# Rows by head, then token, in the queries, scores and sums of the second layer's attention

**Trace summary.** How to read it: one execution, slowest core, us unless ns; L and a number is a source line. 1 busy time by engine, 2 the same in 40 slices (tenths; PEclk the granted TensorE clock), 3 DMA queues, 4 the chain that set the end, 5 groups by cost and what they waited for, 6 DMA issues and landing times. The chain is left out here.

```text
span 1749.3 us, 36355 instructions
## 1 busy us (share of the span) xinstructions
PE 1590.5 (91%) x14184; PEld 1298.5 (74%) x14184; DVE 1109.2 (63%) x2577; ACT 957.7 (55%) x1574; POOL 506.2 (29%) x498
## 2 busy tenths in 40 slices
PE   4899999977998898798999999976889999999977
PEld 3788888866885466686788888855668888888866
DVE  6777777745447653546677667745466676666645
ACT  3566666644544443542666666644345667655643
POOL 2222222205547520352222222004443233332012
PEclk9999999997999899899999999977999999999968
DMA  4111111005520112231111111003111111100020
GB/s 153 41 42 42 41 41 41 2 2 169 161 70 12 43 54 91 67 86 51 52 52 53 52 52 52 2 25 108 35 36 37 37 37 37 37 1 1 2 64 29
DMA packets 40480, 87.99 MB, mean 50 GB/s; under 512 B 7720, under 2 KB 28248, under 8 KB 37112
## 3 DMA queue, kind: packets, MB, share of 16 engines
q1 hardware_dynamic: 38120, 78.96, 14.2%
q0 software_dynamic: 2192, 6.72, 1.4%
HBM read 85.20 MB, written 0.46 MB: 49 GB/s over the span
## 5 line engine op out<-in xcount | busy, mean ns | idle before, releaser
L268 POOL TENSOR_TENSOR C<-area,C 128x750 fp32r<-128x750 f32 x96 | 173.9, 1831 | 363.8 <-ACT C L1182 363.8
L1238 ACT ACTIVATE area<-P 125x448 f32<-125x448 f32 x384 | 204.0, 542 | 98.0 <-PE P L708 96.4
L620 PE MATMUL P<-C,ws 128*128 128x500 f32 x864 | 216.9, 400 | 13.2 <-POOL C L268 12.6
L620 PEld LDWEIGHTS P<-C,ws 128*128 128x128 f32 x864 | 159.0, 191 | 49.3 <-issue 20.1
L1731 DVE COPY area<-P 125x448 f32<-125x448 f32 x192 | 119.6, 623 | 101.8 <-PE P L708 101.2
L620 PE MATMUL P<-ws,C 128*125 128x256 f32 x1152 | 145.9, 284 | 3.0 <-DVE flags L1586 1.8
L620 PEld LDWEIGHTS P<-ws,C 128*125 128x125 f32 x1152 | 138.3, 186 | 11.7 <-issue 7.5
L726 PE MATMUL P<-area,v 125*32 125x112 f32 x4608 | 143.3, 265 | 2.1 <-ACT hT L1249 2.1
L687 PE MATMUL P<-K,Qm 32*112 32x500 f32 x1728 | 137.6, 415 | 7.6 <-DVE v L1680 4.1
L726 PEld LDWEIGHTS P<-area,v 125*32 125x32 f32 x4608 | 107.2, 111 | 42.8 <-issue 16.8
L1680 DVE COPY v<-P 125x512 f32<-125x512 f32 x144 | 94.0, 686 | 46.9 <-PE P L726 24.4
(11 more groups left out here) (294 smaller groups left out, 3140.5 us busy)
## 6 DMA issues: line engine op xcount, KB each, us to landing
area<-in_ctxT SPq DMA_DIRECT2D x24, 1500.0 KB, 6.6
wu<-in_up SPq DMA_DIRECT2D x37, 256.0 KB, 3.1
wu<-in_up SPq DMA_DIRECT2D x36, 192.0 KB, 3.0
maskf<-in_mask SPq DMA_DIRECT2D x16, 328.1 KB
wd<-in_down SPq DMA_DIRECT2D x37, 128.0 KB, 2.1
win<-in_wo SPq DMA_DIRECT2D x4, 512.0 KB, 4.2
wd<-in_down SPq DMA_DIRECT2D x18, 96.0 KB, 2.0
maskraw<-in_mask SPq DMA_DIRECT2D x8, 187.5 KB
```

Source lines behind the costliest of these rows:

```text
L268: nc.gpsimd.tensor_tensor(C[:, 1, o, c0:c0 + NCTX // 2], ctxT[:, o, c0:c0 + NCTX // 2], C[:, 0, o, c0:c0 + NCTX // 2].bitcast(F32), ALU.su ...
L620: ins = nc.tensor.matmul(out, w(wi, k), x(xi, k), start=first and j == 0, stop=last and j == 2)
L1238: nc.scalar.activation(PT[0:CT, p % 2, g, 0:4 * PR], P[TURN[g]][0:CT, 0:4 * PR], ACT.Copy).then_inc(sem("pt_act"), 1)
```

**Old kernel.**

- median of 3 runs: 1747.86 us
- lowest, highest: 1744.43, 1750.6 us
- profiled execution: its own time: 1751.14 us
- profiled execution: span: 1749.3 us
- mean granted TensorE clock: 0.947
- TensorE busy: 1590.5 us, 91%
- VectorE busy: 1109.2 us, 63%
- ScalarE busy: 957.7 us, 55%
- GpSimd busy: 506.2 us, 29%

**Task.**

```python
kv_c = kv @ W_kvc                       # 64 wide
q_c = q @ W_dq                          # 96 wide
q_nope = (q_c @ W_uq).reshape(b, lq, H, HD)      # H = 16 heads
q_rope = _rope((q_c @ W_qr).reshape(b, lq, H, R), lq)
k_nope = (kv_c @ W_uk).reshape(b, lk, H, HD)
v      = (kv_c @ W_uv).reshape(b, lk, H, HD)
k_rope = _rope(kv_c @ W_kr, lk)
scores = (einsum(q_nope, k_nope) + einsum(q_rope, k_rope)) * scale
good   = (k_ids <= seg_id) & (k_ids >= seg_id - 8)
attn   = softmax(where(good, scores, NEG))
out    = einsum(attn, v).reshape(b, lq, H * HD) @ W_o
```

**Change tried.** Inside a group of eight tokens the 128 rows are now ordered by head, then token. `qeff` becomes 64 groups by 16 heads by 8 tokens, so that a head's write has runs of eight neighbouring words, 128 words apart, where it had single words 16 apart. The weights of the score matmul stay 128 neighbouring words. `blk` is brought to the new order in two transposes by TensorE, with a reordering copy by ScalarE between them and a plain copy behind them. The first transpose stands behind the compression of the queries, the second behind the second head. The copies of the sums read runs of eight words of PSUM where they read words 16 apart.

```diff
-        qeff = area[:, 0:8192].rearrange("p (b q h) -> p b q h", b=NB, h=16)
+        qeff = area[:, 0:8192].rearrange("p (n h t) -> p n h t", n=NB * 8, h=16)
...
 # GpSimd, head loop
-                    dst = qeff[64:128, :, :, hh]
-                    G_.tensor_tensor(dst, dst, rope2[hh % 4].rearrange("p (b q) -> p b q", b=NB), ALU.add).then_inc(sem("qr_added"), 1)
+                    dst = qeff[64:128, :, hh, :]
+                    G_.tensor_tensor(dst, dst, rope2[hh % 4].rearrange("p (n t) -> p n t", t=GT), ALU.add).then_inc(sem("qr_added"), 1)
...
 # TensorE, ahead of the heads
-                last.then_inc(sem("pre1_psum"), 1)
+                pe.wait_ge(sem("w1_in"), 16 * 17)
+                nc.tensor.transpose(P[7][0:GW, 128:256], blk, ident[:, :]).then_inc(sem("pre1_psum"), 1)
...
-                        last = nc.tensor.matmul(P[3][:, GW * g:GW * g + GW], qeff[:, b, GT * g:GT * g + GT, :].rearrange("p q h -> p (q h)"),
+                        last = nc.tensor.matmul(P[3][:, GW * g:GW * g + GW], qeff[:, 8 * b + g, :, :].rearrange("p h t -> p (h t)"),
...
 # TensorE, head loop, behind head(hh)
+                    if hh == 1:
+                        pe.wait_ge(sem("blk_turned"), 1)
+                        pe.wait_ge(sem("wuvo_ready"), 1)
+                        nc.tensor.transpose(P[3][:, 0:GW], qT[0:GW, 0, 0:128], ident[0:GW, 0:GW]).then_inc(sem("blk_psum"), 1)
+                    if hh == 7:
+                        pe.wait_ge(sem("blk_sb"), 1)
...
 # ScalarE
+                nc.scalar.activation(qT[0:GW, 0, 0:128].rearrange("p (h t) -> p t h", t=GT),
+                                     P[7][0:GW, 128:256].rearrange("p (t h) -> p t h", t=GT), ACT.Copy).then_inc(sem("blk_turned"), 1)
...
-                            src = P[6 + j][64 * e:64 * e + 64, 0:128 * m].rearrange("p (t h x) -> p h t x", h=8, x=2)[:, :, :, e]
-                            last = nc.scalar.activation(ocT[64 * e:64 * e + 64, :, b * QP + GT * 4 * j:b * QP + GT * 4 * j + GT * m], src, ACT.Copy)
+                            src = P[6 + j][64 * e:64 * e + 64, 0:128 * m].rearrange("p (t h x q) -> p h x t q", h=8, x=2, q=GT)[:, :, e, :, :]
+                            last = nc.scalar.activation(ocT[64 * e:64 * e + 64, :, b * QP + GT * 4 * j:b * QP + GT * 4 * j + GT * m].rearrange("p h (t q) -> p h t q", q=GT),
+                                                        src, ACT.Copy)
...
-                    nc.scalar.activation(qeff[0:64, :, :, hh], P[4 + 2 * (hh % 2)][0:64, :].rearrange("p (b q) -> p b q", b=NB),
+                    nc.scalar.activation(qeff[0:64, :, hh, :], P[4 + 2 * (hh % 2)][0:64, :].rearrange("p (n t) -> p n t", t=GT),
                                          ACT.Copy).then_inc(sem("qn_taken"), 1)
+                    if hh == 1:
+                        act.wait_ge(sem("blk_psum"), 1)
+                        nc.scalar.activation(blk, P[3][:, 0:GW], ACT.Copy).then_inc(sem("blk_sb"), 1)
...
 # VectorE, head loop
-                    V.tensor_tensor(qeff[64:128, :, :, hh], b8(P[4 + 2 * (hh % 2)][64:128, :]), b8(cosq[64:128, :]), ALU.mult)
+                    V.tensor_tensor(qeff[64:128, :, hh, :], by8(P[4 + 2 * (hh % 2)][64:128, :]), by8(cosq[64:128, :]), ALU.mult)
                     V.tensor_tensor(rope2[hh % 4], P[5 + 2 * (hh % 2)][0:64, :], sinq[0:64, :], ALU.mult).then_inc(sem("qr_taken"), 1)
...
+                dve.wait_ge(sem("blk_sb"), 1)
                 maxima1(0)
```

More of the change, by code:

```diff
@@ L1999, in window @@
                 by72 = lambda y: y.rearrange("p (g n) -> p g n", g=NG)
-                b8 = lambda y: y.rearrange("p (b q) -> p b q", b=NB)
+                by8 = lambda y: y.rearrange("p (n t) -> p n t", t=GT)
                 steps1 = [0]
```

**After the run.** The kernel now needs 0.53% less time.

The changed kernel takes 1739.67 us (median of 22 runs, 1733.38 to 1747.17), the kernel before 1749.45 us (22 runs, 1740.81 to 1754.75): a ratio of 0.9947, 95% interval [0.9934, 0.996], so 0.5% faster. The profiled execution of the changed kernel is its fastest run: 1733.38 us, a span of 1731.6 us and a mean clock of 0.957. The difference of the two profiled spans (17.7 us) is therefore larger than that of the medians (9.8 us).

The account below looks back on a forecast made before the run. VectorE was taken to bound the early query heads and TensorE at clock 0.50 the later ones. Gains of 2.6 + 0.7 = 3.3 us less 0.5 us for the mask gave about -2.8 us: 1744.8 us, 8 in 10 between 1738 and 1750.

Parts of the forecast that it names:

- the likeliest case: Whole kernel: a net gain of about 2.8 us, a time within 0.3% of the kernel before; chance 0.57.
- luck with the clock: Later heads of the query stage: no fall of TensorE's clock would give some 6 us more; no chance of its own.
- The price of a strided write: Query writes per head: runs of eight save about 0.37 us on VectorE, 0.35 us on GpSimd, rather more on ScalarE.
- ScalarE off the path: Query heads: ScalarE's write saves rather more than 0.37 us per head, but the summed gain counts nothing for it.
- TensorE's gap and the low clock would stay: Later query heads: the gap (1.55 us of work in 4 us) stays, TensorE at clock 0.50 binds, shorter writes hide.
- The direct gain, 3.3 us: Query stage: 2.6 us from some seven early heads, plus 0.7 us from the last head's write and add.
- VectorE setting the pace: Early query heads, TensorE at full clock: VectorE's 1.06 + 0.68 = 1.74 us per head bounds, giving 7 x 0.37 = 2.6 us.
- The cost of the mask's turn, 0.5 us: Two small transposes and two small copies added for the mask, the first transpose ahead of the first head: 0.5 us charged.
- The sums' copies: Copies of the sums to the output layout: as many elements moved as before, off the path, no gain counted.
- The strongest way to a slower kernel: Gather's landing and GpSimd's adds stall VectorE longer, TensorE's gap grows, more heads at clock 0.50: about 1752 us; slower 0.11.

**Why the range held and the size of the gain did not.**

**Main cause.** The change made the kernel 9.8 us faster (1749.45 to 1739.67 us, ratio 0.9947) by what it does to VectorE's write and GpSimd's add of the query's rotary half. With those two alone put back to words 16 apart, the kernel took 1751.08 us beside 1748.55 us of the kernel before (ratio 1.0005): the whole gain was gone. With ScalarE's write alone put back it took 1741.2 us (0.995). With the new layout of the queries in the kernel before and nothing else it took 1738.77 us beside 1748.76 us (0.9948). In the profiles the larger part of the gain comes by way of TensorE: the kernel before has two stands of it in the middle of the head loop, 1.76 and 2.45 us, with its clock at 0.50 for some 13 us from between them on, and the changed kernel's profile has neither.

The predicted time was 1744.8 us with a range of 1738 to 1750 us; the measured one lies in it. But the likeliest case was a gain of 2.8 us, within 0.3%, and it was 9.8 us, 0.5%. The range held because it left room for luck with the clock, not because the sum was right. (From 1747.86 us a gain of 2.8 gives 1745.1 us, not 1744.8; this changes nothing.)

**The price of a strided write: right.** The forecast was 0.37 us less per head on VectorE, 0.35 on GpSimd, more on ScalarE. Measured: 1056 to 695 ns, so 0.36; 1621 to 1328 ns, so 0.29 (0.25 in the other half of the adds); 1036 to 592 ns, so 0.44. The Trainium skill, "SBUF — State Buffer", section "Door 1: The DMA port swizzle", says that neighbouring accesses run at full rate only if at least two fall on one 16-byte line. The traces of VectorE and ScalarE agree: words 64 bytes apart took 1.06 us for 512 elements, runs of eight words 0.70 us.

**ScalarE off the path: right.** It saved most per head and its write alone changed nothing measurable.

**The failed step: that TensorE's gap and the low clock would stay.** The prediction saw the gap in the kernel before, where TensorE worked 1.55 us in 4 us, and the 3.95 us multiply-add of VectorE beside GpSimd's adds, but took both as fixed and put their going down as luck worth some 6 us. They were the larger part. In the changed kernel that multiply-add took 0.81 us, TensorE's idle time in the head loop fell from 7.3 to 1.9 us, and its busy time from 43.2 to 36.2 us for the same matmuls and one more, as the granted clock went from 0.83 to 1.00. Of the 12.5 us that the profiled loop lost, 5.5 are idle time and 7.0 are work at full clock, 2.4 GHz, in place of 1.2 GHz. Some of the latter is chance: the first 4 us of the loop ran at clock 0.59 in the kernel before, at 0.60 with the layout alone, and at 1.00 in the changed kernel.

A pair of traces without that chance is the changed kernel and the one with VectorE's and GpSimd's accesses put back: both start the loop at full clock, and GpSimd waits 2.28 and 2.29 us for the gather. Their loops took 38.10 and 47.74 us. Of the difference, 1.7 us had built up when GpSimd's first add behind the gather began (23.6 against 25.3 us after the loop's start), 3.8 us came from there to the matmuls that need the multiply-add (4.4 against 8.2 us), and 4.2 us behind them (10.1 against 14.2 us), where the clock was at 0.50 for some 7 us and the last wait for GpSimd took 2.44 instead of 1.73 us.

The prediction also put the fall of the clock behind the wrong stand. In the kernel before the clock was down by 576.0 us, ahead of TensorE's stand for the multiply-add (577.5 to 579.9 us) and behind the 1.76 us for which it had stood for VectorE, as VectorE had for GpSimd and GpSimd for the gather. With VectorE's and GpSimd's accesses put back it held through the same first stand (1.74 us) and fell just after the second had begun. With the layout alone VectorE waited 3.1 us and TensorE 1.26 us, the multiply-add took 0.75 us, and the clock did not fall until the loop was over. So the two stands belong together, and these traces do not say what each costs alone.

The kernel before with six sine buffers instead of four, so that VectorE need not stand for GpSimd while it waits for the gather, has neither stand: its multiply-add took 0.73 us, its loop 42.78 us instead of 50.57 us, and it ran 1743.32 us beside 1748.76 us with all writes strided (ratio 0.9971, interval 0.9952 to 0.9989). That is 5.4 us, with no shorter write in it.

The runs, and not only the profiles, point at the clock. Its mean over all runs is 0.9490 in the kernel before and 0.9483 with both accesses put back, against 0.9526 in the changed kernel and 0.9522 with the layout alone and with six buffers. Among the runs of one kernel a mean clock higher by 0.001 goes with a time shorter by about 1.1 us. By an estimate from these two figures some 4 of the 9.8 us came with the clock.

The Trainium skill, "SBUF — State Buffer", section "Who interferes with whom", says that a VectorE instruction with two inputs in SBUF contends with a GpSimd instruction that reads SBUF. The multiply-add has two such inputs. The traces agree: in the kernel before it took 0.74 us in the batches, where GpSimd has no adds, and 1.87 and 3.95 us beside adds. They also show that it need not stand for long: in the changed kernel it ran beside a pair of adds and took 0.81 us, while the pair took 2.93 us where others took 2.52.

**The direct gain, 3.3 us: near, and a little too large.** It was 2.6 us for seven early heads and 0.7 us for the last. Up to GpSimd's first add behind the gather the profiled loops differ by 1.7 us (the pair above), and by 2.0 us between the kernel before and the layout alone, which both start at a low clock, with the wait for the gather taken off. TensorE's last wait for GpSimd fell from 2.36 to 1.73 us. The row that was read as VectorE setting the pace, 549 to 553 us, does not say so: TensorE was busy for all of the 4.00 us there, VectorE for 2.91.

**What does not fit.** VectorE's write alone put back, with GpSimd's add even faster than in the changed kernel, cost about 6 us (1745.68 us, ratio 0.9984, interval 0.9968 to 1.0001). Its one profile shows neither stand, and its loop and batches match those of the layout alone within 0.2 us. Its mean clock over the runs is 0.9483, as low as that of the kernels with the gap; by the same estimate that makes 4 to 5 of the 6 us. In which stage it fell in those runs stays open.

**The cost of the mask's turn, 0.5 us: too small to see.** The kernel without it is as fast as the kernel with it. The sums' copies, predicted to stay the same, took 378 and 312 ns per form after, 378 and 313 ns before.

**The strongest way to a slower kernel,** a longer stand of VectorE and a wider gap to about 1752 us, did not occur in any profiled execution of a kernel with dense accesses of VectorE.

**What stays open.** GpSimd's own share. The kernel meant to isolate it, with GpSimd's write alone strided, made its add faster than in the changed kernel (1.12 us instead of 1.33), so it says nothing on a slow one. Some of the gain can also be given back behind the loop: with the layout alone, and with VectorE's write alone put back, the 96 us of batches ran at clock 0.90 and took 103 us, behind a last wait of 1.73 and 1.87 us of TensorE; in the changed kernel they held clock 1.00 behind the same wait of 1.73 us. So the length of that wait alone does not decide it.

**What to carry to other kernels.**

Ask of a gap whether the change moves what makes it. A gap of TensorE that comes from two other engines meeting at a bad moment can be removed by a change that shifts them, here by shorter instructions or by two more buffers, and it can cost twice: the idle time, and the matmuls at half clock. Look where the clock falls before you say which wait made it fall. Order the elements so that each engine writes runs of neighbouring words, and value the saving only on the engines that the waits name: the engine that saved most here gained nothing.

**What was not expected of the hardware.**

The same multiply-add of VectorE, behind the gather, took 0.73 to 0.95 us beside GpSimd's adds in five of the eight profiled executions and 1.28 us in a sixth, but 3.95 and 3.96 us in the two kernels with strided adds and four buffers. Earlier in the same loops another one took 1.08 to 1.87 us. Behind the gather it ended 0.5 us after the end of one of the adds in every one of the eight, as if it had waited for that add to end, and in the six short cases the add behind took 0.4 to 0.5 us longer. In the two long cases it started 1.1 us after the first of three back-to-back adds and ended 0.5 us after the third, so it was let in neither between the first and the second nor between the second and the third. What decides that was not found.

GpSimd's add of 512 elements took 1.57 to 1.62 us with one operand read and written 16 words apart, 1.33 us with runs of eight, and 1.07 to 1.12 us with a strided write but both reads from one dense buffer, 1.04 to 1.10 us with the write into that buffer too. Its price seems to lie in what it reads; whether the words' distance or the second buffer counts more, no run here separates.
